# Causal attention moved from bf16 parts fetched through DRAM to fp32 on four row tiles of the matmul array

## The chip, the cores and the metric

The kernel runs on the 8 NeuronCores of one Trainium2 chip. Two cores share one of the four sequences: each does the whole attention of its sequence and half of the output features of the expert stage. No core talks to another. The metric is the device time of the slowest core in microseconds (us). A core has five engines: TensorE (PE; the loads of its stationary operand are PEld), VectorE (DVE), ScalarE (ACT), GpSimd (POOL) and SyncE (SP), which here issues nearly all transfers.

## The reference

```python
h = _layernorm(x, axis=-1) * (1 + ca) + sa
x = x + ga * _L0_attn_ref(h, L0_attn_Wq, L0_attn_Wk, L0_attn_Wv, L0_attn_Wo)
h = _layernorm(x, axis=-1) * (1 + cb) + sb
x = x + gb * _L0_ffn_ref(h, L0_ffn_gate_w, L0_ffn_w_gate, L0_ffn_w_up, L0_ffn_w_down)
```

x is 4 sequences of 512 tokens by 128 features. Attention has 16 heads of 8 features with rotary embedding, a causal mask and an exact softmax. The second part sends the tokens through 8 experts: a softmax over the experts gives affinities, each expert takes its 128 best tokens, runs a gated network of 512 inner units on them, and the results are added back at the tokens' places.

## The kernel before

A token tile is 128 tokens, so a sequence has four. Scores are worked out twice: once with queries on the partitions, to find each query's largest score (`max_scores`, L730, with the causal mask added by a bf16 matmul at L732, and the reduction over keys on VectorE in `take_maxima`, L1173); and once with keys on the partitions (`exp_scores`, L753) with the maximum already subtracted, for the exponential on ScalarE (L566). GpSimd clears the half above the diagonal (L445). TensorE then multiplies the probabilities into the values (`weigh`, L787, and `weigh_last`, L802), whose extra column of ones gives the sum that VectorE divides by.

The scores are bf16 products. An fp32 query or key is the sum of three bf16 parts, and one matmul of 96 rows (plus 3 rows for the maximum's own three parts) adds all their cross products. A head's rows are therefore copies of its parts, spread over 99 partitions, in `q_rows` and `k_rows`. For the first four heads TensorE makes these rows with selection matrices. For the twelve others the parts are written to a scratch array in DRAM (L312, L315) and read back with every part repeated (L302 and L306, in `load_rows`, 3 groups of 4 heads). The maxima of heads 4 to 15 are turned on TensorE (L778) and sent to their three rows by a small transfer for each pair of heads (L326). SP issues all of that in one order, and puts the loading of an expert's weights (L294, 640 KB each) behind each of those small transfers.

The work goes by 8 pairs of heads. The order on TensorE is written out in tables (`MAX_AFTER`, `TURN_AFTER`, `WEIGH_AFTER`): maxima of a later pair stand between the six chunks of second scores of this one. PSUM banks are given by fixed lists. Each engine runs its own program in order and waits on semaphores.

After the last pair the output is turned, divided, turned back, projected and added to x tile by tile (L802 to L824), normalised again, and turned into affinities (`affinity`, L1306). Then come the experts, from `spread_affinity` (L943) to `result` (L1381).

## Time and profile before

| | us |
|---|---|
| three runs | 141.89, 146.5, 140.8; median 141.89 |
| span of the profiled execution, slowest core | 140.9 |
| spans of the 8 cores | 134.2 to 140.9 |
| until the first attention transfer is issued | 20.6 |
| attention, to the last residual | 20.7 to 90.2 |
| experts, from the affinities | 95.7 to the end |

The page gives the profiled execution by its span, 140.9 us from the first instruction to the last; it includes the storing of the output. The times of the runs are whole-device times, so the median stands 1.0 us above this span. TensorE is busy for 111.4 us of it (79%), VectorE 83.9, ScalarE 63.4, GpSimd 49.0. A busy share is an average over stages with different limits; the rows below are cut by stage.

### The profile page before, as it was taken

What the parts mean: (1) busy time and instruction counts of PE and PEld (TensorE: products, weight loads), DVE (VectorE), ACT (ScalarE), POOL (GpSimd) and SP (SyncE); (2) the same over time, 40 slices, a digit from 0 to 9 for tenths busy, and PEclk for the clock granted to TensorE, in tenths of its full rate; (3) what the DMA queues carried; (4) which work ended last, traced back from release to release, by engine and by line L of the source; (5) the groups of instructions that cost most, each with busy time, mean ns of one, the idle gap of its engine ahead of it and who ended that gap; (6) DMA issues with size and microseconds to landing.
All of it is one profiled execution on the core that took longest, in us unless ns stands there. A gap on an engine that the chain in (4) does not pass through costs nothing.

```text
span 140.9 us, 3067 instructions; the slowest of 8 cores (134.2 to 140.9 us)
## 1 busy us (share of the span) xinstructions
PE 111.4 (79%) x1115; PEld 72.9 (52%) x1115; DVE 83.9 (60%) x267; ACT 63.4 (45%) x125; POOL 49.0 (35%) x146
## 2 busy tenths in 40 slices
PE   4779989940088660499999999858999999999982
PEld 1156533520035330155533456534797999999970
DVE  2854697970039591047843145867868887798531
ACT  3729276630037450136769674666342432342420
POOL 7850594123002751015566241276003113321330
PEclk9999999995559999569999999997799999999999
DMA  4740007122211171150555690000000000000001
GB/s 84 245 129 0 0 0 261 38 97 88 84 79 78 74 208 77 48 179 9 188 137 212 212 383 3 0 0 0 5 0 2 5 0 7 0 5 0 0 7 37
DMA packets 4318, 10.50 MB, mean 74 GB/s; under 512 B 1039, under 2 KB 2191, under 8 KB 4303
## 3 DMA queue, kind: packets, MB, share of 16 engines
q1 hardware_dynamic: 4303, 10.30, 22.4%
q8 instruction: 9, 0.15, 0.4%
q14 instruction: 6, 0.05, 0.1%
HBM read 9.21 MB, written 1.05 MB: 73 GB/s over the span
## 4 chain that ended last, share of the span: by engine, by line
PE 57%; DMA 24%; DVE 8%; ACT 4%; SPq 2%; issue 2%; POOL 1%; DVEq 0%; POOLq 0%; ACTq 0%
DMA k_rows<-qk_scratch 10%; DMA q_rows<-mx_rows 7%; PE bank L1022 6%; PE bank L753 6%; PE bank L787 6%; PE bank L1010 5%; DMA wmod_sb<-in_wmod 4%; PE bank L730 4%; PE bank L982 4%; PE bank L652 4%; ACT probs_mem L566 3%; PE bank L1036 2%; PE bank L681 2%; PE bank L1052 2%; DMA qk_scratch<-parts 2%; PE bank L802 2%
## 5 line engine op out<-in xcount | busy, mean ns | idle before, releaser
L566 ACT ACTIVATE probs_mem<-bank 128x512 f32<-128x512 f32 (+2 forms) x48 | 23.5, 528 | 28.4 <-PE bank L753 27.9
L1173 DVE TENSOR_REDUCE mx<-bank 128x2 f32<-128x1024 f32 (+3 forms) x32 | 24.9, 821 | 16.6 <-PE bank L732 16.6
L730 PE MATMUL bank<-k_rows,q_rows 128*128 128x256 bf16 (+2 forms) x64 | 16.6, 327 | 10.3 <-DMA k_rows<-qk_scratch 9.8
L445 POOL TENSOR_SCALAR_AFFINE_SELECT probs_mem<-probs_mem 128x256 f32<-128x256 f32 x32 | 12.9, 407 | 31.4 <-ACT probs_mem L566 31.0
L753 PE MATMUL bank<-q_rows,k_rows 128*128 128x512 bf16 (+3 forms) x64 | 15.9, 320 | 6.9 <-DMA q_rows<-mx_rows 6.3
L1319 DVE SCALAR_TENSOR_TENSOR rotated<-bank,affinity,later 128x512 bf16<-128x512 f32 (+3 forms) x32 | 15.7, 545 | 0.9 <-PE bank L943 0.9
L652 PE MATMUL bank<-ident_b 128*128 128x512 bf16 x37 | 13.3, 499 | 2.0 <-POOL ident L341 2.0
L730 PEld LDWEIGHTS bank<-k_rows,q_rows 128*128 128x128 bf16 x64 | 6.7, 104 | 14.9 <-DMA k_rows<-qk_scratch 10.3
L753 PEld LDWEIGHTS bank<-q_rows,k_rows 128*128 128x128 bf16 x64 | 5.3, 100 | 15.9 <-issue 7.4
L732 PE MATMUL bank<-mask,ident_b 128*128 128x128 bf16 x64 | 12.7, 231 | 0.0
L482 POOL CAST y_parts<-y 128x64 bf16<-128x64 f32 x7 | 1.7, 236 | 27.9 <-DVE y L1365 27.9
L626 ACT ACTIVATE x_exp<-bank,modulate 128x128 f32<-128x128 f32 x8 | 3.7, 458 | 15.6 <-PE bank L982 15.6
L787 PE MATMUL bank<-probs_mem,v_sb 128*32 128x256 f32 (+2 forms) x120 | 9.8, 406 | 0.2 <-POOL probs_mem L445 0.2
L1010 PE MATMUL bank<-x_exp,weights 128*128 128x128 f32 x64 | 9.2, 287 | 0.0
L1022 PE MATMUL bank<-x_exp,weights 128*128 128x128 f32 x64 | 9.1, 286 | 0.0
L1022 PEld LDWEIGHTS bank<-x_exp,weights 128*128 128x128 f32 x64 | 7.7, 191 | 1.4 <-issue 1.4
L1356 DVE TENSOR_TENSOR rest<-bank,qk 128x512 f32<-128x512 f32 (+1 forms) x9 | 5.6, 631 | 4.2 <-PE bank L1022 3.9
L643 ACT ACTIVATE qk<-bank 128x512 f32<-128x512 f32 (+1 forms) x9 | 4.9, 550 | 6.8 <-PE bank L1010 6.8
L1010 PEld LDWEIGHTS bank<-x_exp,weights 128*128 128x128 f32 x64 | 7.7, 191 | 0.5
L652 PEld LDWEIGHTS bank<-ident_b 128*128 128x128 bf16 x37 | 4.5, 127 | 6.3 <-issue 3.0
L732 PEld LDWEIGHTS bank<-mask,ident_b 128*128 128x128 bf16 x64 | 6.7, 105 | 1.5 <-issue 0.7
L982 PE MATMUL bank<-onehot,xn_parts 128*128 128x128 bf16 x96 | 6.7, 219 | 0.1
(187 smaller groups left out, 207.0 us busy)
## 6 DMA issues: line engine op xcount, KB each, us to landing
weights<-in_expert_w SPq DMA_DIRECT2D x8, 640.0 KB, 5.0
q_rows<-qk_scratch SPq DMA_DIRECT2D x9, 128.0 KB
k_rows<-qk_scratch SPq DMA_DIRECT2D x3, 384.0 KB
probs_mem<-in_rope SPq DMA_DIRECT2D x1, 512.0 KB, 7.3
qk_scratch<-parts SPq DMA_DIRECT2D x1, 512.0 KB, 4.1
wmod_sb<-in_wmod SPq DMA_DIRECT2D x1, 384.0 KB, 6.3
qk_scratch<-parts SPq DMA_DIRECT2D x1, 384.0 KB, 2.9
x_sb<-in_x SPq DMA_DIRECT2D x1, 256.0 KB, 2.8
```

Of the source, the lines that this page charges most:

```text
L445: pool.affine_select(out=w, in_=w, compare_op=ALU.is_ge, fill=0.0, base=0, pattern=[[0, HP], [1, 128]], channel_multiplier=-1).then_inc(pr ...
L566: act.activation(probs(p, t)[:, j:j + heads, :], bank[:, slot, 0:heads * width].rearrange("p (h s) -> p h s", h=heads), ACT.Exp, scale=SCA ...
L652: pe.matmul(bank[:, k, :], ident_b[:, :], ident_b[:, :].unsqueeze(1).to_broadcast([128, T, 128]), start=True, stop=True)
L730: pe.matmul(at[:, :], q_rows[:, head, t * 128:(t + 1) * 128], k_rows[:, head, 0:keys], start=(t == tiles[0]), stop=False)
L732: last = pe.matmul(at[:, t * 128:keys], ident_b[:, :], mask[:, :], start=False, stop=(t == tiles[-1]))
L753: last = pe.matmul(bank[:, slot, j * width:(j + 1) * width], k_rows[:, head, t * 128:(t + 1) * 128], q_rows[:, head, t * 128:S], start=Tru ...
L787: last = pe.matmul(bank[VW * j:VW * (j + 1), OUT_BANK, first * 128:end * 128], v_sb[:, t, g * HG + j, :], probs(2 * g + j // 2, t)[:, j % ...
L982: last = pe.matmul(bank[:, 2, 0:SLOTS], xn_parts[:, t, n, :], onehot[:, e % 2, t, :], start=(t == 0 and n == 0), stop=(t == T - 1 and n == ...
L1010: last = pe.matmul(tiles_of(to)[:, k, :], weights[:, e, k * 128:(k + 1) * 128], x_exp[:, e % 2, :], start=True, stop=True)
L1022: last = pe.matmul(tiles_of(to)[:, k, :], weights[:, e, INNER + k * 128:INNER + (k + 1) * 128], x_exp[:, e % 2, :], start=True, stop=True)
L1173: last = dve.tensor_reduce(mx[:, p, :].rearrange("p (j t) -> p j t", t=T)[:, :, t], bank[:, 2 * slot:2 * slot + HP, first:first + 128 * (t ...
L1319: last = dve.scalar_tensor_tensor(out=beats[:, e % 2, t, 0:width], in0=bank[:, 0, t * 128:S], scalar=affinity[:, t, e:e + 1], in1=later[:, ...
```

## The change

Queries and keys stay in fp32 and on chip. The 128 feature rows are taken as four row tiles of 32 partitions, each with four heads of 8 features. `q_sets[:, j]` holds the queries with only head j of each row tile left non-zero, so a matmul over a row tile's 32 partitions gives head 4i + j. The four row tiles i = 0 to 3 are used by four matmuls in turn that write four different PSUM banks. One of the rows that the zeros leave free takes the maximum: `k_kinds` is a copy of the keys with rows 16 and 24 (for the other half of the sets 0 and 8) of each row tile set to -1, and `place_maxima` adds the turned maxima into `q_sets` at such a row. Nothing is split into parts, and nothing of attention goes through DRAM.

The work goes by 11 units (`UNITS`): a unit is one tile of queries with its keys, for one, two or four heads of each row tile, in the order tile 1 (two units), tile 0 (one), tiles 2 and 3 (four each). Step s of TensorE gives the second scores of unit s (`exp_scores`), the first scores of unit s + 2 (`max_scores`), the turned maxima of unit s + 1, and the products with the values of unit s - 1 (`weigh`). All four row tiles of a unit go in step, one key tile after the other. Seven PSUM banks rotate in the order of `score_uses`: every use waits until the one seven places before it has been read. The output of a finished query tile is turned, divided, projected and normalised between the steps (`FINISH_AFTER`, `TAIL`), in three groups of tiles.

Also changed: the rotary step and the sets of the second half of the tokens are made on GpSimd; the variances come from `bn_aggr`; routing's softmax takes exponential and sum in one ScalarE instruction for each tile; small inputs come in two packed arrays; the weights of all experts are asked for directly behind the inputs. The expert stage is the same code.

```diff
+UNITS = [(1, (0, 1)), (1, (2, 3)), (0, (0, 1, 2, 3))] + [(t, (j,)) for t in (2, 3) for j in range(SETS)]
+TILE_ORDER = (1, 0, 2, 3)
+N_UNITS = len(UNITS)
+GROUPS = (slice(0, 2), slice(2, 3), slice(3, 4))
+
+
+FINISH_AFTER = {4: [("heads", 0)], 5: [("normed", 0)], 6: [("project", 0)], 7: [("centred", 0)],
+                8: [("heads", 1), ("route", 0)], 9: [("normed", 1)], 10: [("project", 1)]}
+TAIL = [("heads", 2), ("centred", 1), ("normed", 2), ("route", 1), ("project", 2), ("centred", 2), ("route", 2)]
+
+ROTATING = 7
+OUT_BANK = 7
+WARM_UP = (9, 2, 3, 2, 2, 2, 3, 5)
 
 PIECES = [((0, IT, 3, 4),)] * (E - 1) + [((0, IT // 2, 3, 4), (IT // 2, IT, 0, 2))]
...
+def score_uses():
+
+    order = [("xn", 0), ("xn", 1)]
+    order += [(n, half) for half in range(2) for n in ("k", "k_turned", "q", "q_turned")] + [("v", 0)]
+    order += [("max", u, i) for u in range(2) for i in range(RT)] + [("turn", 0)]
+    for s in range(N_UNITS):
+        order += [("exp", s, i) for i in range(RT)]
+        if s + 2 < N_UNITS:
+            order += [("max", s + 2, i) for i in range(RT)]
+        if s + 1 < N_UNITS:
+            order.append(("turn", s + 1))
+        order += FINISH_AFTER.get(s, [])
+    return order + TAIL
+
+
+USES = {}
+TOTAL = [0] * ROTATING
+for number, name in enumerate(score_uses()):
+    USES[name] = (number % ROTATING, TOTAL[number % ROTATING])
+    TOTAL[number % ROTATING] += 1
 
...
-            def load_expert(e):
+            sp.dma_start(rope_sb[:, 1, :, :], rope[:, 1, :, :]).then_inc(in_rope[1], 16)
+            sp.dma_start(bits_sb[:, :], bits).then_inc(in_bits, 16)
+            sp.dma_start(wmod_sb[:, 2 * D:], wmod[:, 2 * D:]).then_inc(in_mod_late, 16)
+            for e in range(E):
                 sp.dma_start(weights[:, e, :], expert_w[e]).then_inc(in_expert[e], 16)
-
...
-            sp.wait_ge(k_part3, 2)
-            sp.dma_start(qk_scratch[1].rearrange("n p s -> p n s"), parts[:, 1, :, :]).then_inc(k_stored, 16)
-            sp.wait_ge(q_stored, 16)
-            load_rows(1, 0)
-            sp.wait_ge(k_stored, 16)
-            load_rows(1, 1)
-            for g in range(2, G):
-                load_rows(g, 0)
-                load_rows(g, 1)
-            for p in range(LEAD, PAIRS):
-
-                sp.wait_ge(m_rows, p - LEAD + 1)
-                sp.dma_start(q_rows[ROWS:ROWS_M, p * HP:(p + 1) * HP, :].rearrange("p h s -> p (h s)"),
-                             mx_rows[:, p, :]).then_inc(m_in[p], 16)
-                load_expert(p - LEAD)
-            for e in range(PAIRS - LEAD, E):
-                load_expert(e)
             sp.wait_ge(result_ready, 1)
...
+            def mask_unit(u):
+
+                t, sets = UNITS[u]
+                for i in range(RT):
+                    when_read(pool, "exp", u, i)
+                for n in range(len(sets)):
+                    first = n * 128 * (t + 1) + 128 * t
+                    w = probs[:, u % 3, :, first:first + 128]
+                    last = pool.affine_select(out=w, in_=w, compare_op=ALU.is_ge, fill=0.0, base=0,
+                                              pattern=[[0, RT], [1, 128]], channel_multiplier=-1)
+                last.then_inc(masked, 1)
...
+            def exponentiate(u, i):
+
+                when_full(act, "exp", u, i)
+                if u >= 3 and i == 0:
+                    act.wait_ge(weighed, u - 2)
+                act.activation(probs[:, u % 3, i, 0:width(u)], bank[:, bank_of("exp", u, i), 0:width(u)], ACT.Exp,
+                               scale=SCALE).then_inc(free[bank_of("exp", u, i)], 1)
...
+            def max_scores(u, i, n):
+
+                t, sets = UNITS[u]
+                at, rt = score_bank("max", u, i), rows(i)
+                steps = len(sets)
+                if n == 0:
+                    when_free(pe, "max", u, i)
+                if n < steps:
+                    j = sets[n]
+                    last = pe.matmul(at[:, n, :], q_sets[rt, j, t * 128:(t + 1) * 128],
+                                     k_kinds[rt, j // 2, 0:128 * (t + 1)], start=(n == 0), stop=False)
                 else:
...
-                    pe.wait_ge(tile_copied, t + 1)
+                    slot, c = divmod(n - steps, RT)
+                    last = pe.matmul(at[:, slot, 128 * t + 32 * c:128 * (t + 1)],
+                                     shifted[rt, 96 - 32 * c:224 - 32 * c], causal[rt, 0:128 - 32 * c],
+                                     start=False, stop=(n == 5 * steps - 1))
+                if n == 5 * steps - 1:
+                    last.then_inc(full[bank_of("max", u, i)], 1)
...
+            def exp_scores(u, i, n):
+
+                t, sets = UNITS[u]
+                at, rt = score_bank("exp", u, i), rows(i)
+                slot, kt = divmod(n, t + 1)
+                j = sets[slot]
+                if n == 0:
+                    when_read(pe, "turn", u)
+                    when_free(pe, "exp", u, i)
+                last = pe.matmul(at[:, slot, kt * 128:(kt + 1) * 128], k_kinds[rt, j // 2, kt * 128:(kt + 1) * 128],
+                                 q_sets[rt, j, t * 128:(t + 1) * 128], start=True, stop=True)
+                if n == len(sets) * (t + 1) - 1:
+                    last.then_inc(full[bank_of("exp", u, i)], 1)
...
+            def turn_maxima(u):
+                t, sets = UNITS[u]
+                k = bank_of("turn", u)
+                for i in range(RT):
+                    when_read(pe, "max", u, i)
+                when_free(pe, "turn", u)
+                for n, j in enumerate(sets):
+                    for i in range(RT):
+                        last = pe.matmul(bank[rows(i), k, n * 128:(n + 1) * 128],
+                                         maxima[:, u % 2, j * 128 + i * ROWS:j * 128 + (i + 1) * ROWS], ident[:, :],
+                                         start=True, stop=True)
...
+            def weigh(u):
+
+                t, sets = UNITS[u]
...
+                for n, j in enumerate(sets):
+                    for kt in range(t + 1):
+                        for i in range(RT):
+                            at = n * 128 * (t + 1) + kt * 128
+                            last = pe.matmul(bank[rows(i), OUT_BANK, (j // 2) * 128:(j // 2 + 1) * 128],
+                                             v_sb[:, kt, SETS * i + j, :], probs[:, u % 3, i, at:at + 128],
+                                             start=(j == 0 and kt == 0), stop=(j == SETS - 1 and kt == t))
+                last.then_inc(weighed, 1)
...
+            pe.wait_ge(sets_ready, 3)
+            score_rows([], [(0, i) for i in range(RT)])
+            pe.wait_ge(sets_ready_act, 3)
+            score_rows([], [(1, i) for i in range(RT)])
+            turn_maxima(0)
+            for s in range(N_UNITS):
+                score_rows([(s, i) for i in range(RT)], [])
+                if s + 2 < N_UNITS:
+                    if UNITS[s + 2][0] == 2:
+                        pe.wait_ge(late_sets, 6)
+                    score_rows([], [(s + 2, i) for i in range(RT)])
+                if s + 1 < N_UNITS:
+                    turn_maxima(s + 1)
...
+            def take_maxima(u, i):
+
+                t, sets = UNITS[u]
+                when_full(dve, "max", u, i)
+                first = 120 * sets[0] + i * ROWS + 24
+                dve.tensor_reduce(maxima[:, u % 2, first:first + 120 * (len(sets) - 1) + 1:120], score_bank("max", u, i),
+                                  AX.X, ALU.max).then_inc(free[bank_of("max", u, i)], 1)
+
+            def place_maxima(u):
+
+                t, sets = UNITS[u]
+                when_full(dve, "turn", u)
+                own = q_sets[:, sets[0]:sets[-1] + 1, t * 128:(t + 1) * 128]
+                k = bank_of("turn", u)
+                dve.tensor_tensor(own, own, bank[:, k, 0:128 * len(sets)].rearrange("p (j n) -> p j n", j=len(sets)),
+                                  ALU.add).then_inc(free[k], 1)
...
+                if s + 2 < N_UNITS:
+                    take_maxima(s + 2, 0)
+                    take_maxima(s + 2, 1)
+                if s + 1 < N_UNITS:
+                    place_maxima(s + 1)
+                if s + 2 < N_UNITS:
+                    take_maxima(s + 2, 2)
+                    take_maxima(s + 2, 3)
```

First place, the transfers on SP. Here is its order before, from the rotary parts to the first experts:

```order
L312 DMA qk_scratch<-parts 128x3x512
L315 DMA qk_scratch<-parts 128x4x512
L302 DMA q_rows<-qk_scratch 32x1x2048 x3
L306 DMA k_rows<-qk_scratch 96x1x2048
L302 DMA q_rows<-qk_scratch 32x1x2048 x3
L306 DMA k_rows<-qk_scratch 96x1x2048
L302 DMA q_rows<-qk_scratch 32x1x2048 x3
L306 DMA k_rows<-qk_scratch 96x1x2048
L326 DMA q_rows<-mx_rows 3x8x128
L294 DMA weights<-in_expert_w 128x1280
```

and now, from the first input to the output:

```order
L282 DMA x_sb<-in_x 128x512
L283 DMA wmod_sb<-in_wmod 128x256
L284 DMA attn_sb<-in_attn_w 128x512
L285 DMA rope_sb<-in_rope 128x512
L286 DMA attn_sb<-in_attn_w 128x256
L287 DMA rope_sb<-in_rope 128x512
L288 DMA bits_sb<-in_bits 128x480
L289 DMA wmod_sb<-in_wmod 128x512
L291 DMA weights<-in_expert_w 128x1280 x8
L293 DMA out_x<-result 128x256
```

The 20 transfers of parts and maxima are gone, and no expert's weights wait for an attention step any more.

Second place, TensorE in the middle of attention. Before, a piece of a pair of heads (`q_rows,k_rows` are second scores, `k_rows,q_rows` with `mask,ident_b` first scores, `probs_mem` the products with the values):

```order
L753 MATMUL bank<-q_rows,k_rows 128x512
L730 MATMUL bank<-k_rows,q_rows 128x256
L732 MATMUL bank<-mask,ident_b 128x128
L730 MATMUL bank<-k_rows,q_rows 128x128
L732 MATMUL bank<-mask,ident_b 128x128
L730 MATMUL bank<-k_rows,q_rows 128x256
L732 MATMUL bank<-mask,ident_b 128x128
L730 MATMUL bank<-k_rows,q_rows 128x128
L732 MATMUL bank<-mask,ident_b 128x128
L753 MATMUL bank<-q_rows,k_rows 128x384
L787 MATMUL bank<-probs_mem,v_sb 32x256 x4
```

and now step 8, with a query tile of four key tiles (L660 second scores, L641 and L645 first scores and their mask, L685 the turn, L703 the products, L719 the output):

```order
L660 MATMUL bank<-q_sets,k_kinds 128x128 x16
L641 MATMUL bank<-k_kinds,q_sets 128x512 x4
L645 MATMUL bank<-bits_sb 128x128 x4
L645 MATMUL bank<-bits_sb 128x96 x4
L645 MATMUL bank<-bits_sb 128x64 x4
L645 MATMUL bank<-bits_sb 128x32 x4
L685 MATMUL bank<-ident,maxima 32x128 x4
L703 MATMUL bank<-probs,v_sb 32x128 x16
L719 MATMUL bank<-ident,o_raw 128x128 x2
```

A score matmul now takes one of four row tiles instead of the whole array, the mask goes from 1 matmul for each tile and head to 4, and each step has all its second scores ahead of all its first scores.

## Rows read from the trace of the kernel before

**Rows 1.** Page, part 4: shares of the chain that ended last.

```profile
PE 57%; DMA 24%; DVE 8%; ACT 4%; SPq 2%; issue 2%; POOL 1%; DVEq 0%; POOLq 0%; ACTq 0%
```

**Rows 2.** Table by stage: busy us (instructions) per engine, clock, DMA share, GB/s.

```profile
20.70:30.60 9.90, 8.70 (x66) 4.55 (x66) 8.08 (x17) 5.79 (x11) 3.27 (x11) 1.00 0.41 131
30.60:39.40 8.80, 0.00 (x0) 0.00 (x0) 1.02 (x2) 0.42 (x1) 1.36 (x8) 0.57 0.25 86
52.00:58.30 6.30, 0.04 (x1) 0.00 (x0) 1.30 (x2) 0.00 (x0) 1.08 (x6) 0.80 0.23 79
63.00:82.40 19.40, 18.87 (x197) 8.77 (x190) 10.04 (x20) 14.36 (x31) 10.24 (x34) 1.00 0.51 172
82.40:88.00 5.60, 5.58 (x100) 3.85 (x100) 2.53 (x12) 2.87 (x9) 1.62 (x4) 1.00 0.35 142
95.70:140.90 45.20, 41.62 (x568) 35.92 (x568) 31.80 (x138) 15.09 (x29) 10.05 (x34) 0.96 0.02 5
```

**Rows 3.** Chain that ended last: start us, length us, what.

```profile
25.74 13.64 DMA k_rows<-qk_scratch
...
47.93 10.34 DMA q_rows<-mx_rows
58.32 0.61 PE bank L753
...
95.45 0.20 DVE affinity L1306
...
138.30 0.48 DVE result L1381
```

**Rows 4.** Same chain, TensorE pieces of 128 output columns, with counts.

```profile
83.35 1.01 PE bank L802 x32
84.69 0.79 PE bank L802 x24
85.86 0.57 PE bank L802 x16
87.08 0.35 PE bank L802 x8
...
98.89 0.26 PE bank L968 x10
...
101.75 1.04 PE bank L1010 x8
...
115.14 0.47 PE bank L1036 x16
```

**Rows 5.** Timeline of TensorE in the projections: start, length, instruction, count.

```profile
11.41 1.91 PE L678 MATMUL bank<-h_t,attn_sb 128*128 128x256 f32 x4
13.12 3.56 PE L681 MATMUL bank<-h_t,attn_sb 128*128 128x512 f32 x6
16.52 1.05 PE L684 MATMUL bank<-attn_sb,h_t 128*128 128x128 f32 x8
```

**Rows 6.** Timeline of VectorE: a reduction of 512 and one of 256 columns together.

```profile
30.62 1.02 DVE L1173 TENSOR_REDUCE mx<-bank 128x2 f32<-128x512 f32 x2 [0.70 <-PE bank L732]
```

**Rows 7.** Groups by shape: busy us, mean ns, idle before it.

```profile
L1173 DVE TENSOR_REDUCE mx<-bank 128x2 f32<-128x512 f32 x8 | 5.5, 689 | 1.5 <-PE bank L732 1.5
L1173 DVE TENSOR_REDUCE mx<-bank 128x2 f32<-128x256 f32 x8 | 3.3, 416 | 0.0
L566 ACT ACTIVATE probs_mem<-bank 128x512 f32<-128x512 f32 x24 | 14.0, 600 | 21.4 <-PE bank L753 21.3
L566 ACT ACTIVATE probs_mem<-bank 128x384 f32<-128x384 f32 x16 | 7.8, 491 | 5.0 <-PE bank L753 4.6
L445 POOL TENSOR_SCALAR_AFFINE_SELECT probs_mem<-probs_mem 128x256 f32<-128x256 f32 x32 | 12.9, 407 | 31.4 <-ACT probs_mem L566 31.0
L1232 DVE TENSOR_TENSOR x<-bank,x_sb 128x128 f32<-128x128 f32 x4 | 1.2, 289 | 0.3 <-PE bank L824 0.2
L1145 DVE TENSOR_TENSOR qk<-rotated 128x256 f32<-128x256 f32 x2 | 1.5, 770 | 0.0
```

1197 lines of the change are left out of this document (478 added, 719 removed), and 5 rows, old and new, of the table WEIGH_AFTER.

## The prediction

> **What bounds the kernel now.** I read the chain's shares first [rows 1]: TensorE carries 57% of it, transfers 24%. The table by stage [rows 2] shows where. In 30.6 to 39.4 us TensorE runs nothing, and in 52.0 to 58.3 us next to nothing: 15.1 us of stall, and no other engine is busy either. The chain names them [rows 3]: one read of repeated key rows takes 13.64 us, and the maxima of one pair are on their way for 10.34 us, on a queue that carries bulk rows ahead of them. From 63.0 to 82.4 us TensorE is busy 18.87 of 19.4 us [rows 2]. The experts take 45.2 us from 95.7 to the end [rows 2], and their code stays. So the change can win the two stalls, and it replaces the 67 us from 20.7 to 88.0 by another kind of work. It is priced stage by stage, on the span of 140.9 us; the median of the runs stands 1.0 us higher, which I add at the end.
>
> **Price of a score matmul.** An fp32 matmul of 128 columns appears as two records. On the whole array eight of them (four matmuls) span 1.05 us with their drain, about 0.11 each [rows 5]. On four column tiles, groups of 8, 16, 24 and 32 records take 0.35, 0.57, 0.79 and 1.01 us [rows 4]: every further eight, that is four matmuls at once, cost 0.22 us, as much as one whole-array matmul. So column tiles run fully side by side. Four row tiles are not in the trace. Bounds for a round (one 128-column matmul on each of four row tiles): 0.22 us if row tiles behave as column tiles do, 0.88 us if their eight records run one after the other. I take 0.22, the nearest row, since there too each tile has its own loads and its two records. Mask matmuls are bf16 and short: ten such records take 0.26 us [rows 4], so 0.027 each, 0.43 us for the 16 of a set.
>
> The page "TensorE: Matmul & The Clock Gate" of the Trainium skill (Part 3, the mechanism) speaks against this: matmuls start and end strictly in program order. The second record of tile 0 needs the first to have left its rows, so tile 1 would start late and a round would cost 0.43 us. The column tiles, whose two records stand in the same order, do not bear that out [rows 4]. What it would give is the first rival.
>
> **Start.** Before, the projections begin at 11.41 us, behind modulation weights of 384 KB. Now 128 KB of them come second in the queue, so warm-up, modulation and turns end at about 8.6 us. Four records of 256 columns took 1.71 us to the next instruction, 1.67 ns a column; the eight of 128 columns take 0.86 ns a column [rows 5]: the rate doubles on the way. Sixteen such records now, half at each rate, end near 13.5; values and gates add 1.9. VectorE needs its rotary products and sets by then: four products, two sums, three sets, about 4.5 us behind the first projection (a sum of 256 columns took 0.77 [rows 7]), all hidden. First scores start at 15.5 us (bounds 14 and 18.5, for one rate throughout). Two units of first scores, 1.7 us each, with the eighth bank waiting for VectorE's first reduction, which stands behind 1.5 us of gate work: 19.8 us.
>
> **One period.** TensorE's sum for a late step is 4 rounds of second scores (0.88), 4 of first scores with mask (1.31), a turn (0.22) and 4 rounds of products (0.88): 3.3 us. But the banks make a longer loop. From the end of the first scores of unit s + 1: VectorE reduces two row tiles and places the older maxima; TensorE gives unit s's second scores; the last row tile of the next first scores must wait for the bank of the first exponential, seven uses back; then come its rounds and all the mask. A reduction of 512 columns takes 0.69 us and 0.61 in sequence, as a pair of 0.689 and 0.416 took 1.02 [rows 6, 7]; one of 384, 0.47. Placing 128 columns costs 0.29 [rows 7], 256 and 512 by the same slope 0.42 and 0.69. Exponentials 0.60 and 0.49 [rows 7]. Four handovers make 0.5, as TensorE's drain alone is 0.13 (0.35 against 0.22, [rows 4]). A late period: 1.22 + 0.29 + 0.88 + 0.60 + 1.31 + 0.5 = 4.8 us. Where an output step took a bank (after steps 4 to 8), the second scores wait for a third reduction too: 5.4. The nine periods in order: 6.2 (four masks of the tile-0 unit), 4.7, 4.7, 4.0, 4.0, 4.7, 5.1, 5.4, 5.4, together 44.2 us. That ends at 64.0. Within a period ScalarE has four exponentials (2.1 us) and GpSimd one select of 512 columns (at most 0.82, twice the 0.407 for 256 [rows 7]; I take 0.8), both hidden; GpSimd's rotary half and the experts' 5 MB of weights are off the loop as well.
>
> **End of attention.** After the last first scores: four reductions and a placing 2.9, second scores of unit 9 0.9, unit 10's bank waits for the routing logits on VectorE, so its scores end at 6.5; four exponentials and 0.75 us of copies between them 9.5, select 10.4, products 11.3. So 75.3 us. The last tile then passes copy, turn, division, turn, copy, projection, residual, statistics, centring, turn, copy, routing and softmax. Before, that was 8.2 us from the last products at 87.43 to the affinities at 95.65 [rows 3, 4]; two slow additions there (1.8 us) go, two copies and a turn come, other groups' work stands between: 7.5. Affinities at 82.8.
>
> **Experts.** 45.2 us [rows 2]. The warm-up ahead of them is shorter, and TensorE idles in the chain before: I add 1.5 us (0 to 3). Sum: 82.8 + 45.2 + 1.5 + 1.0 = 130.5 us, predicted 130.
>
> **Rivals.**
> 1. *Row tiles share the array two at a time.* A round costs 0.44. The second scores add 0.88 us in seven units and 0.66 in four, 8.8 us; first scores of the nine periods add 7.0, those of units 0 and 1 1.3. Time 147: slower by 3.6%. The 17 us hang on 0.22 us a round, so the gain of 11.4 us is used up at a round of about 0.37 us. For it: whole-array records in the expert part run at 1.04 / 8 = 0.13 [rows 4], not at 0.11, so something besides streaming binds there. Against it: groups of L802, and L1036, whose 16 records of 64 columns on two column tiles take 0.47 us [rows 4]. Chance 0.16.
> 2. *Loads of the stationary operand one after the other.* Each record needs its own load of 128 columns. If a row tile's load blocks the others', a round costs 0.88, and first scores at least that for each set. Second scores add 26, first scores 5: time about 162. Chance 0.10. The same page (LDWEIGHTS) gives loads of 32 and of 128 rows the same length, which leaves this open; "TensorEngine Tiling (Array Packing)" (Key Properties) says that tiles load in parallel, which would exclude it. No row here has row tiles.
> 3. *The loop is longer than I count.* Output steps on VectorE (statistics and centring of the first two tiles, 2 us) or mode changes between row tiles, column tiles and the whole array come into it; 1 us more in each period: 139 to 141, no difference. Chance 0.13.
> 4. *The change does less on chip than it says:* some path through DRAM stays. The order of SP has none, so under 0.01.
>
> Forecast case 0.61, and its own range is 123 to 137: every period 0.7 us off either way gives 6 us.
>
> **How the numbers follow.** A measurement here tells about 2% from no change. The forecast case lies wholly below 139 but for 0.02; of rival 3, 0.04 is faster, 0.08 the same; of rival 1, 0.03 is the same and 0.13 slower; rival 2 is slower. Faster 0.64, same 0.13, slower 0.23. The range leaves out rival 2 and the best twentieth: 122 to 148.
>
> **What would show it.** In the new profile no transfer in the chain after the inputs; first scores from about 15 to 16 us; a round of L660 at 0.22 us (the 32 records of four rounds in 0.9 us) for the forecast, 0.44 or 0.88 for the rivals; periods of 4.7 to 5.5 us in which TensorE waits on VectorE's L1014 and then on ScalarE's L472; affinities at 80 to 86 us; 45 to 47 us from there to the end. It is wrong if rounds are slower, if the wait ahead of second scores is for GpSimd or a copy, or if the clock granted in attention falls below 1.00 for long, as 0.57 in the stall of 30.6 to 39.4 [rows 2].

## The result: slower, by a clock that the prediction took for granted

The changed kernel takes 148.69 us (median of 4 runs, 148.39 to 149.12), the kernel before 141.35 beside it: a ratio of 1.053, 95% interval 1.048 to 1.059. I had predicted 130, range 122 to 148. Before, the chain had 24% of transfers [rows 1]; that is gone as forecast. The page of the changed kernel (busy times, the granted clock in 40 slices, the shares of the chain):

```profile
PE 128.8 (87%) x1803; PEld 100.8 (68%) x1803; DVE 79.2 (54%) x266; ACT 50.0 (34%) x114; POOL 38.4 (26%) x92
...
PEclk9999888768888888875556865555588888888888
...
PE 77%; DVE 11%; issue 5%; ACT 4%; POOL 1%; POOLq 0%; DVEq 0%; ACTq 0%
```

The row PEclk is the one to read. Before, nothing but full clock and the half clock of the stalls stands there (values between are means over both) [rows 2]. Now an 8 stands from a tenth of the span on, in stretches where TensorE is busy throughout. By stage, the slowest core (columns: busy time and count of each engine, then the clock as a share of 2.4 GHz, DMA share, GB/s):

```profile
core 1: us, PE busy (x) PEld busy (x) DVE busy (x) ACT busy (x) POOL busy (x), PEclk, DMA share, GB/s
...
8.70:12.40 3.70, 3.67 (x18) 3.29 (x19) 2.74 (x8) 1.52 (x5) 0.71 (x1) 1.00 1.01 294
12.40:14.40 2.00, 2.00 (x19) 1.84 (x17) 1.22 (x2) 1.94 (x7) 1.92 (x4) 0.86 1.03 300
14.40:24.40 10.00, 8.57 (x245) 6.93 (x248) 6.48 (x15) 2.06 (x4) 7.80 (x12) 0.81 1.01 331
24.40:60.90 36.50, 35.35 (x634) 25.68 (x636) 18.41 (x40) 13.69 (x31) 6.95 (x13) 0.78 0.05 19
60.90:71.10 10.20, 7.34 (x94) 4.00 (x93) 3.80 (x12) 2.62 (x6) 2.56 (x4) 0.65 0.01 2
71.10:85.70 14.60, 12.55 (x218) 10.14 (x217) 5.55 (x18) 5.71 (x16) 3.21 (x6) 0.63 0.01 2
85.70:93.80 8.10, 3.35 (x12) 2.35 (x13) 3.01 (x15) 3.31 (x13) 2.76 (x7) 0.52 0.00 0
93.80:147.20 53.40, 49.79 (x564) 43.39 (x564) 32.42 (x138) 15.47 (x30) 8.86 (x34) 0.74 0.01 4
```

The clock is 1.00 for most of the projections and falls to 0.81 near their end, at 12.3 to 13.0 us on the eight cores. It never comes back to 1.00: it is 0.81, or 0.50 behind stretches with gaps, to the end, on all of them (means of 0.749 to 0.776, against 0.902 to 0.949 before). The experts, whose code is the same, take 53.4 us where they took 45.2 [rows 2]. Beside this one stretch is slow by itself, 60.9 to 71.1 us with 7.34 us busy of 10.2. The chain of waits and then TensorE's timeline there:

```profile
60.85 1.29 DVE maxima L1005 x2
62.34 1.20 DVE maxima L1005 x2
63.53 0.39 DVE stats L1038 x2
64.35 0.39 DVE x_centred L1045 x2
64.88 0.46 PE bank L734 x2
```

```profile
61.03 0.98 PE L703 MATMUL bank<-probs,v_sb 128*32 128x128 f32 x24
64.88 0.46 PE L734 MATMUL bank<-ident,x_centred 128*128 128x128 f32 x2 [2.86 <-DVE x_centred L1045]
65.27 1.94 PE L660 MATMUL bank<-q_sets,k_kinds 32*128 32x128 f32 x31
```

TensorE waits in order for the turn of the centred tiles (L734), and VectorE comes to the centring only behind four reductions (`maxima`). The 31 records of L660 behind that take 1.94 us: the clock is now 0.50, up to about 80 us.

Two questions follow: what brings the 0.81 and what it costs, and what the wait at 61 us costs. Each kernel below ran beside the kernel before on the same chip, on four chips in all. The weights held back, the zeros in the score matmuls, the short fillers and the late centring share one chip; the kernel before with early weights, with both of its edits, and the zeros in the projections share another. The granted clock of each core of each timed run is known too. So I count *pairs*: cores 0-1, 2-3, 4-5, 6-7 in one run. A pair *fell* if it shows the 0.81. In each of some 100 runs both cores of a pair fell or neither did. Of the changed kernel's 16 pairs all fell, of the kernel before's 11 of 160, on three of the four chips. A ratio to the kernel before is taken over executions whose two halves of the chip agree in span and clock, so it need not be the quotient of the medians.

### The profile page after: what moved, and what is told of

The parts are those of the page before. It is cut to its first block, busy times and chain, and to the rows that moved or that the text cites. A ratio compares the mean times of both kernels' runs of the same rounds, so it can differ in the third digit from the quotient of the medians.

```text
span 147.2 us, 4396 instructions; the slowest of 8 cores (142.3 to 147.2 us)
## 1 busy us (share of the span) xinstructions
PE 128.8 (87%) x1803; PEld 100.8 (68%) x1803; DVE 79.2 (54%) x266; ACT 50.0 (34%) x114; POOL 38.4 (26%) x92
## 4 chain that ended last, share of the span: by engine, by line
PE 77%; DVE 11%; issue 5%; ACT 4%; POOL 1%; POOLq 0%; DVEq 0%; ACTq 0%
PE bank L660 11%; PE bank L641 8%; PE bank L850 7%; PE bank L703 7%; PE bank L862 7%; PE bank L822 5%; DVE maxima L1005 5%; PE bank L645 3%; PE bank L685 3%; PE bank L584 3%; PE bank L876 3%; PE bank L892 3%; PE bank L614 3%; ACT probs L472 2%; PE bank L789 2%
## 5 line engine op out<-in xcount | busy, mean ns | idle before, releaser
L1005 DVE TENSOR_REDUCE maxima<-bank 128x1 f32<-128x384 f32 (+3 forms) x44 | 26.0, 636 | 27.0 <-PE bank L645 27.0
L472 ACT ACTIVATE probs<-bank 128x512 f32<-128x512 f32 (+1 forms) x44 | 22.1, 568 | 45.4 <-PE bank L660 45.3
L641 PE MATMUL bank<-k_kinds,q_sets 32*128 32x256 f32 (+3 forms) x128 | 23.4, 563 | 0.5 <-ACT probs L472 0.3
L356 POOL TENSOR_SCALAR_AFFINE_SELECT probs<-probs 128x512 f32<-128x512 f32 x16 | 9.9, 635 | 47.6 <-ACT probs L472 47.6
L660 PE MATMUL bank<-q_sets,k_kinds 32*128 32x128 f32 x320 | 18.3, 342 | 1.8 <-DVE q_sets L1014 1.3
L660 PEld LDWEIGHTS bank<-q_sets,k_kinds 32*128 32x128 f32 x320 | 15.4, 233 | 4.3 <-DVE q_sets L1014 2.7
L1119 DVE SCALAR_TENSOR_TENSOR beats<-bank,affinity,later 128x512 bf16<-128x512 f32 (+3 forms) x32 | 15.7, 547 | 1.4 <-PE bank L783 1.4
L703 PE MATMUL bank<-probs,v_sb 128*32 128x128 f32 x320 | 14.0, 329 | 2.0 <-POOL probs L356 2.0
L641 PEld LDWEIGHTS bank<-k_kinds,q_sets 32*128 32x128 f32 x128 | 10.1, 227 | 5.9 <-ACT probs L472 2.8
L703 PEld LDWEIGHTS bank<-probs,v_sb 128*32 128x32 f32 x320 | 11.4, 134 | 2.6 <-POOL probs L356 2.2
L645 PEld LDWEIGHTS bank<-bits_sb 32*128 32x128 bf16 x256 | 7.9, 103 | 5.1 <-issue 4.8
L645 PE MATMUL bank<-bits_sb 32*128 32x64 bf16 (+3 forms) x256 | 9.9, 214 | 0.0
```

The source lines that it names most:

```text
L356: last = pool.affine_select(out=w, in_=w, compare_op=ALU.is_ge, fill=0.0, base=0, pattern=[[0, RT], [1, 128]], channel_multiplier=-1)
L472: act.activation(probs[:, u % 3, i, 0:width(u)], bank[:, bank_of("exp", u, i), 0:width(u)], ACT.Exp, scale=SCALE).then_inc(free[bank_of("e ...
L641: last = pe.matmul(at[:, n, :], q_sets[rt, j, t * 128:(t + 1) * 128], k_kinds[rt, j // 2, 0:128 * (t + 1)], start=(n == 0), stop=False)
L645: last = pe.matmul(at[:, slot, 128 * t + 32 * c:128 * (t + 1)], shifted[rt, 96 - 32 * c:224 - 32 * c], causal[rt, 0:128 - 32 * c], start=F ...
L660: last = pe.matmul(at[:, slot, kt * 128:(kt + 1) * 128], k_kinds[rt, j // 2, kt * 128:(kt + 1) * 128], q_sets[rt, j, t * 128:(t + 1) * 128 ...
L703: last = pe.matmul(bank[rows(i), OUT_BANK, (j // 2) * 128:(j // 2 + 1) * 128], v_sb[:, kt, SETS * i + j, :], probs[:, u % 3, i, at:at + 12 ...
```

## Experiments on the clock

**Weights held back.** The expert weights stream at 294 to 331 GB/s beside the projections and first scores (table above); before, that stretch had no transfer.

```diff
+            sp.wait_ge(weighed, 4)
             for e in range(E):
                 sp.dma_start(weights[:, e, :], expert_w[e]).then_inc(in_expert[e], 16)
```

> The changed kernel, with the loads of the eight experts' weights (5 MB, in its trace from about 9 to 26 us) held back until TensorE has finished the products of unit 3, at about 34 us. Nothing is left out. Theory A (the load on TensorE alone brings the granted clock down: in the changed kernel it falls from 1.00 to 0.81 at 12.5 us on all eight cores, in the middle of dense fp32 matmuls): the clock falls to 0.81 at about the same time, between 12 and 16 us, and the time is 146 to 151 us, as the changed kernel's 148.7. Theory B (the bulk transfers beside the dense matmuls are needed for the fall; in the kernel before no transfer ran from 11 to 20 us and the clock stayed at 1.00): the clock stays at 1.00 at least up to 34 us, first scores of unit 9 end 4 us or more sooner than 60.8 us, and if it stays for good the experts take 45 to 46 us instead of 53.4; time 132 to 142 us.

148.49 us, but not as either theory had it: 12 of 20 pairs fell. In the profiled execution pairs 0-1 and 2-3 kept their clock, 4-5 lost it at about 56.5 us, beside the held weights, 6-7 at 10.6 to 10.8 us, with no transfer beside, though the inputs' transfers had ended under 1 us before (core 6 moves 160 GB/s from 9 to 10 us). Core 0, then core 6, same columns:

```profile
10.00:12.00 2.00, 2.00 (x11) 1.76 (x10) 1.90 (x6) 0.88 (x3) 0.41 (x1) 1.00 0.00 1
...
25.00:60.00 35.00, 31.49 (x643) 22.35 (x643) 20.64 (x49) 13.58 (x31) 7.44 (x12) 0.98 0.48 150
...
95.00:132.00 37.00, 34.09 (x500) 30.91 (x499) 26.56 (x114) 11.67 (x23) 7.85 (x28) 1.00 0.02 6
```

```profile
10.00:12.00 2.00, 2.00 (x10) 1.72 (x9) 1.88 (x6) 0.80 (x3) 0.43 (x1) 0.87 0.00 0
...
25.00:60.00 35.00, 34.33 (x675) 24.70 (x672) 18.36 (x39) 12.70 (x30) 7.26 (x12) 0.81 0.32 93
...
95.00:132.00 37.00, 36.29 (x419) 31.74 (x418) 26.10 (x115) 11.21 (x23) 6.08 (x23) 0.74 0.01 2
```

So the stream of weights is no condition (6-7), but a part of the cause: on this chip 37 of 40 pairs fell in the kernel with late centring (below), which has the stream, against 12 of 20 here. And this kernel prices the fall: the median span of fallen cores is 144.5 us, of the others 133.8: **10.7 us**, same program, same executions. In other kernels the same comparison gives 7.5 to 11.7 us.

**Short first fillers.** The filler matmuls ahead of the projections bring TensorE to full rate early.

```diff
-WARM_UP = (9, 2, 3, 2, 2, 2, 3, 5)
+WARM_UP = (1, 1, 3, 2, 2, 2, 3, 5)
```

> The changed kernel with the first two runs of filler matmuls cut from 9 and 2 to 1 and 1 (bf16 matmuls of 512 columns whose results are never read), so that TensorE does about 4 us less ahead of the projections. Nothing of the computation is left out. Theory A (load on TensorE, added up over its first 12 us, brings the clock to 0.81): the fall comes later by 2 to 5 us, at 14.5 to 18 us, or not at all. Theory B (transfers beside dense matmuls): the fall stays at 12 to 13.5 us, since projections and transfers are where they were. Whatever the theory, the projections may start at the half clock, which costs up to 3 us: time 146 to 152 us unless the clock stays at 1.00 for good, when it is 132 to 140 us.

140.60 us (ratio to the kernel before 0.988, 0.982 to 0.994; the forecast for this case was 132 to 140), and none of 36 pairs fell: the second outcome of theory A, against B as it stands, since stream and projections lie side by side here too. The timeline of its slowest core, then that of the changed kernel's:

```profile
7.94 5.35 PE L614 MATMUL bank<-h_t,attn_sb 128*128 128x256 f32 x16
13.13 1.05 PE L619 MATMUL bank<-attn_sb,h_t 128*128 128x128 f32 x8
```

```profile
8.73 3.69 PE L614 MATMUL bank<-h_t,attn_sb 128*128 128x256 f32 x16 [0.59 <-ACT h_t L440]
12.26 1.10 PE L619 MATMUL bank<-attn_sb,h_t 128*128 128x128 f32 x8
```

The same 16 records of projections take 5.35 us in place of 3.69, for most of them run at half rate: 3 or 4 records begin in each us from 8 to 11 us, 6 or 7 in the changed kernel. The column of the clock reads 1.00 there in both, so at a kernel's start the rate has to be read from the records. The projections lost 1.7 us by it, and the kernel took 8.1 less than the changed kernel. Whether the fillers' own load or the full rate in the projections is what matters is not separated here, since this edit takes away both.

**Zeros in the score matmuls, zeros in the projections.** The first edit clears the query operand of every score matmul, the second the streamed operand of every projection.

```diff
-        small[:, QMASK + j] = row // HD == j
+        small[:, QMASK + j] = 0
```

> The changed kernel with the column of small constants that picks each head set's rows of the queries set to zero, so that the query operand of every score matmul is all zeros; instructions, sizes and transfers are the same. All scores are then the mask or the maximum alone, and every kept weight is the same, so what it computes in attention is changed. Theory A1 (the fall is tripped by the projections and held by load, whatever the operands of the score matmuls): clock 0.81 from 12 to 13 us on as before, time 146 to 151. Theory A2 (what the score matmuls switch in the array holds the clock down): it falls at 12.5 us, but returns to 1.00 during the first scores, between 15 and 30 us, and attention ends 5 to 8 us sooner: time 134 to 143 us. A bank's round of four row tiles then is also seen at full clock: 0.22 us if my price was right and the 0.36 measured is a clock effect alone, 0.29 if row tiles cost more than column tiles.

148.45 us, 7 of 8 pairs fell, those of the profiled run at 11.7 to 12.6 us: theory A1. What the queries switch in the score matmuls is not what trips it.

```diff
-                act.activation(h_t[:, columns], bank[...], ACT.Identity,
-                               bias=modulate[:, 0, 0:1], scale=modulate[:, 0, 1:2])...
+                act.activation(h_t[:, columns], bank[...], ACT.Copy, scale=0.0)...
```

> The changed kernel with its long first fillers, and the normalised, turned x written as zeros ahead of the projections, so that their streamed operand is zero, and so are queries, keys and values: attention and what follows from it are changed, instructions, sizes, waits and transfers are not. Theory D (what counts is what the operands switch in the array, not how busy it is): no fall at 12 us, the clock stays at 1.00 through the first scores up to the first idle stretch, time 138 to 142 us as with short fillers. Rival (instructions and their rate count, whatever the data): it falls to 0.81 at 12 to 13 us on all eight cores, time 146 to 150.

141.32 us, none of 8 pairs fell. TensorE is as busy in the projections, the stream as strong as in the changed kernel, the clock is 1.00:

```profile
8.70:12.40 3.70, 3.70 (x22) 3.31 (x21) 3.21 (x9) 1.65 (x5) 1.18 (x2) 1.00 1.04 301
12.40:24.00 11.60, 9.46 (x270) 7.81 (x269) 7.56 (x18) 3.54 (x9) 9.97 (x15) 1.00 1.00 316
```

Theory D: what the operands switch counts. The edit zeroes queries, keys and values behind the projections too, so it is the time of the fall in the changed kernel, ahead of the first scores at 14.4 us, that points at the projections. The Trainium skill ("TensorE: Matmul & The Clock Gate", Part 1, the caveat on the peak-current limiter) has this: a limit on current takes the clock to 13/16, 1.95 GHz, when dense matmuls run on several cores, and operands of zeros don't trip it. The 0.81 and the zeros (0 of 8 pairs) agree. That section of the Trainium skill says that the whole die falls; here the unit is the pair, which the measurement decides.

**The same fall made in the kernel before.** In it TensorE waits for its modulation weights ahead of the projections; the changed kernel has no such wait:

```profile
8.02 1.02 PE L661 MATMUL bank<-sc,wmod_sb 128*128 128x1 f32 x4 [2.02 <-DMA wmod_sb<-in_wmod]
```

Three edits: 6 more first fillers, so that TensorE has no gap from 6 to 8 us; all expert weights loaded right behind the inputs; both.

```diff
-WARM_UP = (9, 1, 3, 7, 6, 2, 1, 6)
+WARM_UP = (15, 1, 3, 7, 6, 2, 1, 6)
```

> The kernel before with its first run of filler matmuls lengthened from 9 to 15, so that TensorE no longer idles from 6 to 8 us while it waits for the modulation weights, and has more behind it when the dense fp32 projections begin. No bulk transfer runs beside them there. Nothing is left out. Theory A (what TensorE has done in its first 12 us trips 0.81, whichever kernel it is): the clock falls to 0.81 on some or all cores between 10 and 17 us and stays there, the experts take 50 to 54 us instead of 45.2 and the time is 148 to 153 us. Theory B (bulk transfers must run beside the projections): no 0.81, time 140 to 144. Theory C (it needs the row-tiled score matmuls too): no 0.81, same time.

138.96 us (ratio 0.986, 0.971 to 1.000), no pair of 8 fell; alone this did not confirm theory A.

```diff
+            for e in range(E):
+                load_expert(e)
             ...
-                load_expert(p - LEAD)
-            for e in range(PAIRS - LEAD, E):
-                load_expert(e)
```

> The kernel before, with the loads of all eight experts' weights issued right behind the inputs, so that 5 MB stream beside its dense fp32 projections as they do in the changed kernel, and ahead of its reads of the rows. Nothing is left out. Theory B (bulk transfers beside the projections are a part of what trips the 0.81; with the weights held back in the changed kernel, about 12 of 20 pairs of cores still fell, against all of them): the clock falls to 0.81 in more pairs of cores than in the plain kernel, where none or one of four fell; fallen cores take 7 to 10 us more, 144 to 148. Theory A (TensorE's load alone, transfers have no part): as many pairs fall as in the kernel before. Either way the rows come later behind the bulk, so cores that don't fall may take 140 to 150 us by the first stall alone.

3 of 16 pairs fell, as many as of the kernel before on that chip (6 of 28): alone the stream does nothing that can be told. But the gap is still there, and behind it the clock is low in the projections on the slowest core (below, 0.63 from 9 to 13 us) and on two others, so this kernel has the stream without TensorE at full rate everywhere:

```profile
9.00:13.00 4.00, 4.00 (x14) 2.58 (x13) 2.60 (x4) 3.52 (x3) 0.50 (x2) 0.63 0.97 288
```

The time, 153.54 us, has the late rows in it: unfallen cores have a median of 144.2 us, fallen ones 151.7.

> The kernel before with both: the weights' loads right behind the inputs, and the first run of fillers lengthened from 9 to 15, so that TensorE works without a gap and at full rate into its projections, as in the changed kernel. With the long fillers alone no core fell in two runs. Theory AB (it is the sum: TensorE at full rate on all cores and the stream beside it): most or all pairs of cores fall to 0.81 between 10 and 17 us, more than with either edit alone. Theory K (something of the changed kernel alone, its order of 256-column projections or its row tiles, is needed): few or no pairs fall.

155.95 us (ratio 1.097, 1.078 to 1.117): all 16 pairs fell, on the chip where 3 of 16 did with the stream alone. Core 6:

```profile
9.00:13.00 4.00, 4.00 (x15) 2.21 (x14) 3.49 (x5) 3.54 (x4) 1.47 (x4) 1.00 1.02 323
13.00:20.00 7.00, 6.82 (x43) 3.33 (x41) 5.96 (x14) 4.39 (x11) 5.20 (x9) 0.82 0.97 298
...
90.00:150.00 60.00, 57.53 (x692) 48.11 (x690) 39.02 (x177) 22.80 (x53) 15.05 (x42) 0.81 0.01 2
```

So what brings down nearly every pair is the sum: TensorE busy without a gap and at full rate from its fillers into the fp32 projections, on all cores, and a full stream beside it. Either its gap at 6 to 8 us or its idle queues was enough to keep most pairs of the old kernel up (the run with long fillers alone was on another chip). One thing does not fit a cause in the projections alone: pair 4-5 of this profile was down before any projection. Core 5 stands at 0.81 from 6 to 8 us, where TensorE has only had bf16 fillers on an identity matrix and, from 7.1 us, single-column matmuls. What brought it down so early stays open.

**Which cores are tied.** Neighbours also share a sequence. With the weights held back, the work was dealt out otherwise:

```diff
-        b, share = divmod(core, SHARE)
+        share, b = divmod(core, B)
```

> The changed kernel with the weights held back (in which 12 of 20 pairs of cores fell to 0.81, always both cores of 0-1, 2-3, 4-5 or 6-7 and never one of them), with the work handed out otherwise: the two cores that share a sequence are now 0 and 4, 1 and 5, 2 and 6, 3 and 7. Each core's program is the same and nothing is left out. Theory N (neighbouring cores share what brings the clock down, whatever they compute): they still fall as 0-1, 2-3, 4-5, 6-7, never one alone. Rival S (the data of a sequence decides, as the fall hangs on data): they fall as 0-4, 1-5, 2-6, 3-7, and neighbours differ in some runs. The time is 146 to 149 us by both, as long as one pair falls in each run.

146.87 us; 7 of 16 pairs of neighbours fell, never one core alone. In three of the four runs 0 and 1, or 0 to 3, fell while 4 to 7 did not, so cores of one sequence differed: theory N. The profiled run, by core:

```profile
core 0: 139.3 us, clock 0.864
core 1: 133.4 us, clock 0.898
core 2: 143.6 us, clock 0.763
core 3: 144.1 us, clock 0.763
...
core 6: 143.8 us, clock 0.763
core 7: 145.1 us, clock 0.756
```

## Experiments on the wait, and a faster kernel

**Centring one step later.**

```diff
-FINISH_AFTER = {4: [("heads", 0)], 5: [("normed", 0)], 6: [("project", 0)], 7: [("centred", 0)],
-                8: [("heads", 1), ("route", 0)], 9: [("normed", 1)], 10: [("project", 1)]}
+FINISH_AFTER = {4: [("heads", 0)], 5: [("normed", 0)], 6: [("project", 0)], 8: [("heads", 1), ("centred", 0)],
+                9: [("normed", 1), ("route", 0)], 10: [("project", 1)]}
...
-                    if i == 1 and s == 8:
+                    if i == 1 and s == 9:
```

> The changed kernel with two output steps of the first group of tiles moved one step later in the order written out by hand: the turn of the centred tiles after step 8 instead of 7, the routing logits after step 9 instead of 8, ScalarE's copy between them one step later. Nothing is left out. In the trace of the changed kernel TensorE waits from 62.0 to 64.9 us for VectorE's centring and runs at clock 0.50 from 65 to 80 us. Theory W (the wait in order, and the half clock that follows an idle TensorE, are a loss of their own): the wait goes, first scores of unit 10 end at 66 to 68 us instead of 71.1, less of the stretch to 80 us runs at 0.50, and the time is 141 to 146 us. Rival V (VectorE is what the loop waits for there; the same work later only moves the wait): time 147 to 150 us. Both theories expect the granted clock of 0.81 from 12.5 us on, as this edit leaves the beginning alone.

142.43 us (ratio to the kernel before 1.006, 1.003 to 1.010), 6.3 below the changed kernel: theory W, at the same 0.81 (37 of 40 pairs fell). In its trace the first scores of unit 10 end at 65.5 us in place of 71.0, at clock 0.81.

**Both edits.**

> Both of the earlier edits to the changed kernel together: the first two runs of filler matmuls cut from 9 and 2 to 1 and 1, and the turn of the centred tiles and the routing logits one step later. Nothing is left out. By itself the first took the time from 148.7 to 140.6 us (no core fell to 0.81 in nine runs), the second to 142.4 (all fell, cores 137 to 141 us). Theory (the fall to 0.81 and the wait for centring are two losses that add up): the profile shows 1.00 from 12 us to about 75, no wait of TensorE for centring near 60 us, cores of 127 to 133 us, time 133 to 136. Rival (the half clock after an idle TensorE is paid anyway, by other waits in the tail): 137 to 140 us.

**133.08 us** (132.44 to 133.95; ratio to the kernel before 0.946, 0.932 to 0.960); no pair of 16 fell. The losses add up, and a little more: 8.1 and 6.3 apart, 15.6 together. It beats both kernels. Its slowest core, same columns:

```profile
24.00:61.00 37.00, 34.95 (x779) 25.32 (x774) 20.96 (x45) 14.64 (x34) 8.04 (x13) 1.00 0.03 12
61.00:71.00 10.00, 9.29 (x190) 7.01 (x183) 5.20 (x19) 5.25 (x12) 2.85 (x5) 1.00 0.02 3
71.00:84.80 13.80, 6.92 (x83) 4.86 (x79) 4.71 (x22) 6.36 (x23) 5.05 (x11) 0.62 0.01 1
84.80:130.70 45.90, 41.99 (x564) 36.48 (x564) 31.96 (x138) 15.43 (x30) 9.17 (x34) 0.93 0.02 5
```

What is left is the half clock from about 74 to 91 us, behind gaps of TensorE in the last output steps.

**Fillers in those gaps.**

```diff
+TAIL_FILL = {("normed", 2): 2, ("centred", 2): 6, ("route", 2): 2}
...
+            when_free(pe, "heads", 2)
+            warm_up(8, bank_of("heads", 2))
             weigh(N_UNITS - 1)
             for name, g in TAIL:
+                if (name, g) in TAIL_FILL:
+                    when_free(pe, name, g)
+                    warm_up(TAIL_FILL[name, g], bank_of(name, g))
...
+            warm_up(5, 0)
             pe.wait_ge(aff_ready, 3)
```

> The kernel of both edits, with 23 more filler matmuls (bf16, 512 columns, about 0.21 us each at full clock) in the gaps of the last output steps: 8 ahead of the last products, 2, 6 and 2 ahead of the last turns and the last logits, 5 ahead of the first affinities; each writes the bank that the next real matmul overwrites. In the changed kernel the clock stands at 0.50 from about 86 to 107 us, behind gaps of 0.5 to 2.3 us. Theory F (these gaps bring the half clock, fillers keep it away): no 0.50 between 75 and 95 us on most cores, the first gate matmuls of expert 0 take 1.05 us in place of 2.05, and the time is 4 to 8 us below the kernel of both edits: 126 to 131 us. Rival G (added load trips 0.81, as in the changed kernel): clock 0.81 in the experts, time 138 to 144. Rival H (fillers delay the real matmuls as much as the clock gives back): no difference from the kernel of both edits.

131.74 us (129.69 to 138.19 in five runs; ratio 0.921, 0.907 to 0.934). Theory F: the half clock is gone from the tail on most cores, the experts take 44.7 us:

```profile
71.00:84.60 13.60, 10.71 (x129) 6.40 (x127) 4.88 (x24) 6.76 (x24) 6.04 (x13) 1.00 0.00 1
84.60:129.30 44.70, 39.64 (x565) 34.94 (x563) 31.82 (x138) 15.23 (x30) 9.06 (x34) 1.00 0.02 5
```

Unfallen cores go from a median of 130.2 to 127.2 us, 3.0 less; the medians of the runs differ by 1.3, and the forecast was 4 to 8. One pair of 20 fell, and that run took 138.2. It is not shown that the added fillers did it, as G would have it: none of 16 fell without them, which is no difference, and the fallen cores' mean clock is 0.832 over 136 us, where the others stand at 0.98 to 1.00. By my estimate they were down for some 120 us of it, so from about 14 us on, long before the first added filler (72 us in the profiled run).

**Fillers, and weights held until the first sets.** SP waits for `sets_ready` (3) ahead of the weight loads.

> The fastest kernel so far (short first fillers, centring one step later, fillers in the gaps of the last output steps: 129.7 to 138.2 us in five runs, one pair of cores having fallen in one of them), with the eight weight loads held back until the first sets of the score operands are written, at about 15 us. Nothing is left out. If bulk transfers beside TensorE's load are a part of the cause, no pair falls in any run: 129 to 132 us in each, median 130. If they have no part in it, a pair falls in one run of five as before and the slowest runs are at 136 to 139 us; the median is the same either way within 2 us.

No pair of 16 fell, which can't be told from one of 20, and the time is 138.64 us (ratio 0.977, 0.962 to 0.991), outside what either theory expected. On the slowest core the clock is 0.50 in most of 21 to 38 us. The gaps with the longest idle time there, on the slowest core:

```profile
25.18 0.59 PE L644 MATMUL bank<-k_kinds,q_sets 32*128 32x128 f32 x3 [0.70 <-issue]
...
33.45 1.01 PE L644 MATMUL bank<-k_kinds,q_sets 32*128 32x384 f32 x2 [1.29 <-issue]
```

"issue" means that TensorE waited for nothing that its own rows show. Both waits stand beside the held loads. The queue of instruction loads (q8 in the profile, 16 KB each) gives a hint: on the eight cores there are 11 such waits, of 0.2 to 3.6 us, and each ends 1.3 to 1.6 us after one of these loads has landed. So TensorE's instructions most likely came late behind the bulk; no run takes the bulk away at this place to prove it.

**The price of a round, by itself.** Series of matmuls behind the last instruction of the kernel with short fillers, nothing to wait for.

```diff
+            for n in range(16):
+                for i in range(RT):
+                    pe.matmul(bank[:, i, 0:128], k_kinds[rows(i), 0, 0:128], q_sets[rows(i), 0, 0:128], start=True, stop=True)
...
```

> The changed kernel with the short first fillers, and behind its last instruction series of matmuls on TensorE alone, with nothing to wait for, which measure the disputed price; the time of the run is longer by them (about 35 us) and is of no interest. Each series in its own line: 16 rounds on four row tiles with 128 stationary and 128 moving columns, fp32; 16 rounds on four column tiles; 16 rounds on four row tiles with 32 stationary columns; 16 whole-array matmuls; 8 rounds on four row tiles of 512 moving columns; 16 matmuls on one row tile; then 16 rounds of bf16 mask matmuls of 128 and of 32 columns on four row tiles. Theory L (a row tile's load of 128 stationary columns, twice a matmul, is what binds): 0.29 to 0.31 us a round of the first series, 0.21 to 0.23 of column tiles, and with 32 stationary columns 0.21 to 0.23 as well. Rival M (row tiles stream a little slower, whatever they hold): 0.29 to 0.31 with 32 stationary columns too, and a round of 512 columns takes 1.1 to 1.2 us instead of 0.9. Forecast of my prediction: 0.22 us in all of the first four.

The series at clock 1.00, one row each:

```profile
139.94 3.85 PE L924 MATMUL bank<-q_sets,k_kinds 32*128 32x128 f32 x128
143.72 3.70 PE L927 MATMUL bank<-probs,v_sb 128*32 128x128 f32 x128
147.35 3.70 PE L930 MATMUL bank<-q_sets,k_kinds 32*32 32x128 f32 x128
150.97 3.84 PE L932 MATMUL bank<-q_sets,k_kinds 128*128 128x128 f32 x32
154.74 7.15 PE L935 MATMUL bank<-k_kinds,q_sets 32*128 32x512 f32 x64
161.71 3.60 PE L937 MATMUL bank<-q_sets,k_kinds 32*128 32x128 f32 x30
```

By their starts: 16 rounds on row tiles 3.78 us, 0.236 a round; column tiles 0.227; row tiles with 32 stationary columns 0.226; *one* whole-array matmul 0.236; a round of 512 columns 0.87. So neither theory L nor M; my 0.22 is 7% low. In place a round is 0.28 to 0.30 (in the kernel with short fillers 24 records of L660 stand 0.89 us ahead of the next line at clock 1.00, 32 records 1.10), and late in attention up to 0.37 (32 records in 1.46 us, from 54.24 us on): the rest, 0.16 to 0.18 us a group in the first two, comes at a group's start; that it is the change from one kind of tile to the other is argued, not measured.

## Why the prediction was wrong, by its own steps

| step | predicted | changed kernel | both edits, clock 1.00 |
|---|---|---|---|
| first scores start | 15.5 | 14.4 | 15.8 |
| first scores of unit 1 end | 19.8 | 18.9 | 20.4 |
| of unit 9 | 58.6 | 60.8 | 58.3 |
| of unit 10 | 64.0 | 71.0 | 63.1 |
| last products end | 75.3 | 85.7 | 76.6 |
| affinities | 82.8 | 93.8 | 84.8 |
| from there to the end | 46.7 | 53.4 | 45.9 |

- **Stalls, start and the round by itself: right.** The last column is the kernel with short fillers and late centring, so nearly what the prediction described, and its times lie within 2 us of the forecast. Rivals 1 and 2 (147 and 162 us) fall with 0.236 a round; that 147 is near the measured time is chance. Rival 4 is out: no transfer in the chain.
- **The periods: right in length, wrong in make-up.** The nine periods take 42.7 us in the last column, forecast 44.2. But I had TensorE busy for 3.3 of 4.8 us in a late one, waiting for VectorE and then for ScalarE in the rest. Its waits in the kernel with both edits, 24 to 64 us (total, times, longest, in us):

```profile
PE bank L660 <- DVE q_sets L1014: 1.6, 3, 0.8
PE bank L641 <- ACT probs L472: 0.3, 1, 0.3
```

  TensorE's own work fills the time: four rounds of second scores take 1.1 to 1.5 us against my 0.88, first scores with their mask 2.0 to 2.2 against 1.31. The link over ScalarE's exponential, 0.60 and its handovers, is not in the chain from 24 to 64 us. Two errors cancelled: too little work and a wait too many. That the total came out is luck.
- **The failed step is the clock**, priced at 1.5 us in "Experts" and at nothing in attention: the fall to 0.81 cost 10.7 (fallen against unfallen cores with the weights held back). The prediction named "the clock granted in attention falls below 1.00 for long" as what would make it wrong, but gave it no case and no share of the chances. It read the clock of each stage from the old trace [rows 2] as if it belonged to the stage. It belongs to what the whole chip does at once: the change took away TensorE's gap ahead of the projections and put 5 MB of transfers beside them, "off the loop as well" by my words.
- **The last 5.4 us period was mis-sized:** 10.2 measured, for the wait behind four reductions. I had counted a third reduction there, and VectorE's output steps as rival 3; the wait in TensorE's order and the half clock behind it are a mechanism that neither has. It cost 6.3.
- The sum: the measured 148.7 is 133.1, the time with both losses out, and the 15.6 of the two together. The 133.1 stands 2.6 above my 130.5; the half clock in the tail is worth 3.0 on the unfallen cores.

## What to carry to other kernels

Ask of a change not only what each engine does, but what all cores do at the same moment: this kernel, made denser, brought on the lower clock, and then all of it was slower to the end. Look at the PEclk row first, and at the place where it falls; a run with fewer fillers ahead of dense fp32 work is a cheap first try (8.1 us here). Compare cores of one execution to price it. Where a total comes out as forecast, compare the waits too, not only the times. In an order written out by hand, put a step that waits for VectorE where VectorE has already come past its queue.

## What the hardware showed

- The clock falls for two neighbouring cores together: in 7 of 16 and 12 of 20 pairs with the weights held, in 16 of 16 and 37 of 40 with the stream. It stays down through idle stretches (2.86 us at 62 us here): on every fallen core profiled it came back from 0.50 to 0.81 and never to 1.00.
- Which pairs fall differs from run to run; one pair is enough, since the slowest core counts.
- Four row tiles work fully side by side: four fp32 matmuls of 128 columns take 0.236 us, and one whole-array matmul takes 0.236 us too.
- What exactly sets off the fall stays open, and whether one at 12 us could be ended within a run was not tried.
